# Draining each layer with one whole-width ReLU on ScalarE and one segmented sum on VectorE

### What does this kernel compute?

```python
e = stack([tbl_f[ids[:, f]] for f in range(32)], axis=1)        # 512 x 32 x 64
def _cin_layer(h, h0, W, b):
    x = einsum('bhd,bmd,ohm->bod', h, h0, W.reshape(128, Hn, 32)) + b[None, :, None]
    return relu(x)
x1 = _cin_layer(e, e, W1, b1)                                   # Hn = 32
direct2 = _cin_layer(x1[:, :64], e, W2, b2)                     # Hn = 64
z = sum(concatenate([x1[:, 64:], direct2], axis=1), axis=-1)    # 512 x 192
h = concatenate([z, dense_ctx], axis=1)
h = maximum(h @ W_top1 + b_top1, 0)
h = maximum(h @ W_top2 + b_top2, 0)
y = h @ W_top3
```

### What does the change do?

Each drain was sixteen activations, one for each sample, which applied the ReLU and summed the sample's columns at once. Now ScalarE applies one ReLU to all 1,024 columns, and VectorE sums the columns of every sample in one reduction, `sum1` after layer 1 and `sum2` after layer 2. In VectorE's order, `sum2(t - 1)` stands between `products1(t + 1, 1)` and `products2(t, 1)`, and `sum1(t + 1)` between `products2(t, 6)` and `products2(t, 7)`. `s_x2`, on which TensorE waits before layer 2, now comes from `sum2`; the next ReLU into `x1` waits for `sum1` of the unit before.

```diff
@@ -148,7 +149,8 @@
         s_same_ps = sem("s_same_ps")
         s_xa_ps = [sem(f"s_xa_ps{i}") for i in range(A_ARR)]
         s_mult1, s_mult2 = sem("s_mult1"), sem("s_mult2")
-        s_x1, s_x2 = sem("s_x1"), sem("s_x2")
+        s_x1, s_z1 = sem("s_x1"), sem("s_z1")
+        s_relu2, s_x2 = sem("s_relu2"), sem("s_x2")
         s_top1, s_t1, s_top2, s_t2 = sem("s_top1"), sem("s_t1"), sem("s_top2"), sem("s_t2")
         s_y_ps, s_y, s_out = sem("s_y_ps"), sem("s_y"), sem("s_out")
 
@@ -310,6 +312,7 @@
                     stored(t + 2)
                     load_layer1(t + 2)
                 else:
+                    sp.wait_ge(s_z1, U)
                     sp.dma_start(z1[0:(CTX - 1) * HSTEP + 1:HSTEP], ctxT).then_inc(s_ctx, 16)
                     for dst, src in ((wt1z1_sb, wt1z1), (wt1z2_sb, wt1z2), (wt2_sb, wt2)):
                         sp.dma_start(dst, src).then_inc(s_head, 16)
@@ -387,6 +390,16 @@
                 nc.vector.tensor_tensor(rest_dve[:, nth(u, RESTS_DVE, q) % REST_DVE_RING, :], feat2[:, feat_slot(u, q), :],
                                         part[:, part_slot(u, q), :].bitcast(F32), ALU.subtract).then_inc(s_rest_dve, 1)
 
+            def sum1(u):
+                dve.wait_ge(s_x1, u + 1)
+                nc.vector.tensor_reduce(z1[:, u * UB:(u + 1) * UB], x1[:].rearrange("p (b d) -> p b d", d=D),
+                                        AXIS.X, ALU.add).then_inc(s_z1, 1)
+
+            def sum2(u):
+                dve.wait_ge(s_relu2, u + 1)
+                nc.vector.tensor_reduce(z2[:, u * UB:(u + 1) * UB], x2_ps[:].rearrange("p (b d) -> p b d", d=D),
+                                        AXIS.X, ALU.add).then_inc(s_x2, 1)
+
             dve.wait_ge(s_w1, 64)
             nc.vector.tensor_tensor(w1_sb[:], w1_sb[:], w1b_sb, ALU.add).then_inc(s_w1_ready, 1)
             nc.vector.tensor_tensor(w1x_sum[:], w1x_sb[:, 0], w1x_sb[:, 1], ALU.add).then_inc(s_w1_ready, 1)
@@ -403,6 +416,7 @@
             products_far(0)
             split_far(0)
             layer1(1)
+            sum1(0)
             for t in range(U):
                 if 1 <= t < U - 1:
                     products1(t + 1, 0)
@@ -410,6 +424,8 @@
                 if 1 <= t < U - 1:
                     products_far(t + 1)
                     products1(t + 1, 1)
+                if t >= 1:
+                    sum2(t - 1)
                 products2(t, 1)
                 if 1 <= t < U - 1:
                     split_far(t + 1)
@@ -418,8 +434,11 @@
                 products2(t, 4)
                 products2(t, 5)
                 products2(t, 6)
+                if t + 1 < U:
+                    sum1(t + 1)
                 products2(t, 7)
                 form_rest(t, 15)
+            sum2(U - 1)
             for h, cols in enumerate(HEAD_PARTS):
                 dve.wait_ge(s_y_ps, h + 1)
                 nc.vector.tensor_copy(y_sb[:, cols], y_ps[h]).then_inc(s_y, 1)
@@ -462,27 +481,17 @@
                     act.wait_ge(s_pair2, half2(u - 2, 1))
                 nc.scalar.activation(same_ps, same[:, u % SS], ACT.Copy).then_inc(s_same_ps, 1)
 
-            def drain1(u, samples):
+            def drain1(u):
                 act.wait_ge(s_mult1, (u + 1) * len(MULT1))
                 if u >= 1:
+                    act.wait_ge(s_z1, u)
                     for i in range(A_ARR):
                         act.wait_ge(s_xa[i], u * 16)
-                ps = x1_ps if u else first_ps
-                for b in samples:
-                    cols = slice(b * D, (b + 1) * D)
-                    last = nc.scalar.activation(x1[:, cols], ps[:, cols], ACT.Relu, bias=b1_sb[:],
-                                                accum_out=z1[:, u * UB + b:u * UB + b + 1])
-                if UB - 1 in samples:
-                    last.then_inc(s_x1, 1)
-
-            def drain2(u, samples):
+                nc.scalar.activation(x1[:], (x1_ps if u else first_ps)[:], ACT.Relu, bias=b1_sb[:]).then_inc(s_x1, 1)
+
+            def drain2(u):
                 act.wait_ge(s_mult2, (u + 1) * len(MULTS))
-                for b in samples:
-                    cols = slice(b * D, (b + 1) * D)
-                    last = nc.scalar.activation(x2_ps[:, cols], x2_ps[:, cols], ACT.Relu, bias=b2_sb[:],
-                                                accum_out=z2[:, u * UB + b:u * UB + b + 1])
-                if UB - 1 in samples:
-                    last.then_inc(s_x2, 1)
+                nc.scalar.activation(x2_ps[:], x2_ps[:], ACT.Relu, bias=b2_sb[:]).then_inc(s_relu2, 1)
 
             def relu_top1(h):
                 cols = HEAD_PARTS[h]
@@ -519,7 +528,7 @@
             round_far(0)
             sides_early(1)
             copy_same(1)
-            drain1(0, range(UB))
+            drain1(0)
             act.wait_ge(s_x1, 1)
             for i in range(A_ARR):
                 act.dma_start(xa[:, i, :], xa_src(x1, i)).then_inc(s_xa[i], 16)
@@ -531,12 +540,12 @@
                     round_far(t + 1)
                 copy_xa(t, 1)
                 if t >= 1:
-                    drain2(t - 1, range(UB))
+                    drain2(t - 1)
                 round_part(t, 2)
                 round_part(t, 4)
                 round_part(t, 6)
                 if t + 1 < U:
-                    drain1(t + 1, range(UB))
+                    drain1(t + 1)
                 round_part(t, 8)
                 round_part(t, 10)
                 round_part(t, 12)
@@ -547,7 +556,7 @@
                     copy_xa(t + 1, 0)
                 round_part(t, 14)
             act.wait_ge(s_head, 16 * HEAD_LOADS)
-            drain2(U - 1, range(UB))
+            drain2(U - 1)
             relu_top1(0)
             relu_top1(1)
             relu_top2(0)
@@ -670,7 +679,7 @@
                 layer2(t)
             pe.wait_ge(s_head, 16 * HEAD_LOADS)
             pe.wait_ge(s_ctx, 16)
-            pe.wait_ge(s_x1, U)
+            pe.wait_ge(s_z1, U)
             pe.wait_ge(s_pair2, half2(U - 1, 0))
             pe.wait_ge(s_pair2, half2(U - 1, 1))
             top1(0, U - 2)
```

More of the change, by code:

```diff
@@ L6 @@
 ALU = mybir.AluOpType
+AXIS = mybir.AxisListType
 ACT = mybir.ActivationFunctionType
```

### Where does the old version spend its time?

The page is one execution under the profiler, slowest core; times in us unless marked ns, Lnnn a source line. Parts: engine busy times, 40 slices in busy tenths (PEclk is TensorE's granted clock), DMA queues, the critical chain, the costliest instruction groups (busy, mean ns, idle before and its releaser), DMA issues.

```text
span 1091.8 us, 11847 instructions
## 1 busy us (share of the span) xinstructions
PE 1051.1 (96%) x3272; PEld 607.9 (56%) x3272; DVE 850.6 (78%) x426; ACT 712.5 (65%) x2477; POOL 731.0 (67%) x389
## 2 busy tenths in 40 slices
PE   2599999999999999999999999999999999999989
PEld 1265555556555555655555565555565555556545
DVE  3588888888888888888888888888888888888740
ACT  0466777766676766677676667777666777766643
POOL 6267676767767666766766676776677676756660
PEclk9799999999999999999999999999999999999989
DMA  7866555566645566655556665555676555566200
GB/s 226 319 239 241 175 186 184 204 246 241 224 170 187 183 223 246 236 210 173 186 188 237 245 236 192 179 187 191 246 246 233 176 185 183 207 231 232 78 1 1
DMA packets 76647, 217.57 MB, mean 199 GB/s; under 512 B 11923, under 2 KB 20372, under 8 KB 76580
## 3 DMA queue, kind: packets, MB, share of 16 engines
q1 hardware_dynamic: 71124, 210.12, 53.6%
q0 software_dynamic: 4096, 4.20, 1.6%
q10 hardware_dynamic: 1360, 2.49, 0.6%
HBM read 174.82 MB, written 8.39 MB: 168 GB/s over the span
## 4 chain that ended last, share of the span: by engine, by line
PE 95%; DMA 2%; POOL 1%; ACTq 0%; ACT 0%; issue 0%; DVE 0%; SPq 0%; DVEq 0%
PE x_ps L560 93%; DMA x_sides<-rows 1%; PE x_ps L567 1%; PE x_ps L651 1%; POOL gathered L209 1%; DMA gathered<-in_table,idx 0%; ACT x_ps L482 0%; ACTq L511 0%; PE xa_ps L640 0%; PE xa_ps L639 0%; DVE feat L339 0%; DMA offs_sb<-in_offs 0%; PE x_ps L659 0%; ACTq L503 0%; DVE feat_x L351 0%
## 5 line engine op out<-in xcount | busy, mean ns | idle before, releaser
L216 POOL TENSOR_TENSOR rest_pool<-feat,part 128x1024 fp32r<-128x1024 f32 x256 | 606.2, 2380 | 295.5 <-ACT part L444 262.6
L381 DVE TENSOR_TENSOR feat<-xa_ps,roll 128x2048 f32<-128x2048 f32 x256 | 582.1, 2284 | 146.5 <-PE x_ps L560 146.5
L560 PE MATMUL x_ps<-feat,w_sb 128*128 128x512 f32 x1392 | 646.8, 598 | 17.0 <-DVE feat L339 12.1
L444 ACT ACTIVATE part<-feat 128x1024 fp32r<-128x1024 f32 x288 | 305.9, 1087 | 260.4 <-DVE feat L381 260.4
L560 PEld LDWEIGHTS x_ps<-feat,w_sb 128*128 128x128 f32 x1392 | 262.0, 190 | 258.6 <-issue 221.4
L560 PE MATMUL x_ps<-part,w_part 128*128 128x512 f32 x576 | 271.5, 552 | 0.0
L560 PE MATMUL x_ps<-part,w_rest 128*128 128x512 f32 x576 | 180.4, 394 | 0.0
L560 PEld LDWEIGHTS x_ps<-part,w_part 128*128 128x128 f32 x576 | 109.4, 190 | 113.4 <-issue 107.5
L482 ACT ACTIVATE x_ps<-x_ps,b_sb 128x64 f32<-128x64 f32 x512 | 150.0, 323 | 34.2 <-PE x_ps L560 34.2
L560 PE MATMUL x_ps<-rest_pool,w_part 128*128 128x512 f32 x512 | 160.3, 394 | 0.0
L209 POOL DMA_INDIRECT gathered<-in_table,idx x128 | 124.2, 970 | 34.6 <-issue 30.2
(11 more groups left out here) (36 smaller groups left out, 145.9 us busy)
## 6 DMA issues: line engine op xcount, KB each, us to landing
roll<-rows SPq DMA_DIRECT2D x256, 512.0 KB, 8.0
xa<-x SPq DMA_DIRECT2D x62, 512.0 KB, 5.4
same<-rows SPq DMA_DIRECT2D x32, 512.0 KB, 4.2
x_sides<-rows SPq DMA_DIRECT2D x120, 128.0 KB, 5.4
rows<-gathered SPq DMA_DIRECT2D x61, 128.0 KB, 1.8
gathered<-in_table,idx POOLq DMA_INDIRECT x128, 3.8
x_sides<-rows ACTq DMA_DIRECT2D x8, 128.0 KB, 6.3
xa<-x ACTq DMA_DIRECT2D x2, 512.0 KB, 7.9
```

Source lines behind the costliest of these rows:

```text
L216: nc.gpsimd.tensor_tensor(rest_pool[:, nth(u, RESTS_POOL, q) % REST_POOL_RING, :], feat2[:, feat_slot(u, q), :], part[:, part_slot(u, q), ...
L381: nc.vector.tensor_tensor(feat2[:, slot:slot + 2, :], xa_ps[:, i].unsqueeze(1).to_broadcast([P, 2, N]), roll[:, u % BS, j:j + 2, :], ALU.m ...
L444: nc.scalar.activation(part[:, slot:slot + len(tiles), :], feat2[:, feat:feat + len(tiles), :], ACT.Copy).then_inc(s_part, len(tiles))
L560: last = nc.tensor.matmul(ps[:, c * BANK:(c + 1) * BANK], w, x[:, c * BANK:(c + 1) * BANK], start=start, stop=stop)
```

### What were the times without the change?

| what | value |
|---|---|
| time, median of 3 (lowest to highest) | 1092.1 us (1091.86 to 1092.76) |
| time of the profiled execution | 1093.59 us |
| its span | 1091.8 us |
| TensorE busy | 1051.1 us, 96% |
| VectorE busy | 850.6 us, 78% |
| ScalarE busy | 712.5 us, 65% |
| GpSimd busy | 731.0 us, 67% |
| share of TensorE in the chain that ended last | 95% |
| drain of layer 2 (L482): 512 activations + 512 accumulator reads | 150.0 + 124.8 us |
| drain of layer 1 (L473): 496 activations + 496 accumulator reads | 146.7 + 121.2 us |

### What did the forecast say?

TensorE was taken to bound the kernel: 1092.1 us, plus 49.5 (about 1.65 us standing still in each of 30 turns), less 7 at the edges, made 1134.6. It predicted 1135 us, 8 times in 10 between 1122 and 1150.

### Did it help?

Run time stayed within half a per cent, up by 0.3%.

The changed kernel takes 1095.63 us (median of 20 runs, 1092.79 to 1097.29) against 1092.03 us before (20 runs, 1090.18 to 1093.9). The ratio is 1.003, 95% interval [1.0023, 1.0038]: slower by 3.6 us, where 43 us were forecast. The profiled execution took 1095.66 us, its span is 1093.8 us.

A forecast was written before the change was run, and what follows sets the result against it.

The forecast's parts named there:

- its sign: Whole kernel: slower by over 0.2%, chance 0.93; within 0.2% 0.02; faster by over 0.2% 0.05.
- The chain of waits: VectorE, each middle turn: after the ReLU (527.43) and sum, products2(t, 1) starts about 528.6, split_far 530.8; split_x ready about 533.1.
- the length of `split_far`: VectorE, each middle turn: split_far taken as 2.27 us, so split_x comes about 533.1 and TensorE stands still about 1.65 us.
- The edges: Run's ends: shorter drains give back 2.5 us ahead of the last unit's layer 2, 2.5 last drain, 2 first layer's.
- The other side: Middle turns: ReLU and sum take 1.65 us less, split_x arrives in time, about 1085 us; chance of faster 0.05.
- its edge: Start of the run: the shorter drain of the first layer was estimated to gain 2 us.

### Why was the prediction right in its sign and wrong in its size?

**The main cause of the 3.6 us** is that VectorE, in its fixed order, waits for TensorE's layer 2 and the ReLU before it may sum, and behind that wait stand a pair of products and `split_far`, the VectorE instruction that writes the tile `split_x` for TensorE's next layer 1. TensorE gets `split_x` 0.22 us late in each of 30 turns, 6.5 us; 2.9 us come back at the last unit. With the sum moved behind `split_far` and nothing else changed, TensorE's turn (from one pass on `split_x` to the next) fell from 32.27 to 32.05 us, as before the change, and the kernel took 1087.5 us, less than the 1092 before the change.

**The chain of waits was right.** I put the start of `split_far`, behind the ReLU, the sum and a product pair, 4.6 us after layer 1's first matmul; measured 4.66 (527.65 to 532.31). The estimates for the ReLU (1.03, measured 1.09) and the sum (1.15 from half a product of 2,048 elements, measured 1.14 from start to start) held.

**The step that failed was the length of `split_far`.** I forecast that TensorE would stand still for 1.65 us in each of 30 turns, 49.5 us, and it stood still for 0.22 us, 6.5 in all. In that sum I took 2.27 us from the profile before as what the instruction takes, and moved it to a new time unchanged. It takes 0.74; the other 1.53 us were a wait for GpSimd, shown as its own duration. 1.53 x 30 = 46 us, where the forecast stall was 43 us too long; some 2 of the 3 us between them are that `split_far` started 0.07 us later than forecast. The profile before gave the hint: 512 elements took as long as 2,048 in the product pair ahead of it (2.27 and 2.28 us), the same line's shortest run was 0.74, and a VectorE product of 512 elements a little earlier in that turn took 0.68:

```profile
521.71 0.68 DVE L351 TENSOR_TENSOR feat_x<-x_sides 128x512 f32<-128x512 f32 x1
```

Three runs show what sets it. With a GpSimd subtraction added at its new place it took 1.47 us and the kernel 1114.9 us; with GpSimd held back in the kernel before, it fell from 2.29 to 0.73 us at its old place, beside the same ScalarE drain; and with the sum moved, at its old place again beside GpSimd, it took 2.52.

The Trainium skill has the rule, in "SBUF — State Buffer", section "SBUF: two separate sides": VectorE and GpSimd share a pair of ports to SBUF under an exclusive lock, which an instruction of VectorE with two SBUF inputs contends for only against a GpSimd instruction that reads SBUF; whichever starts first has it until it ends, and the other blocks fully. The traces here agree: in three kernels (before the change, with the GpSimd subtraction added, and with the sum moved) `split_far`, with both tensors in SBUF, the on-chip memory, ended 0.56 us after GpSimd's subtraction in each of the 28 turns in which it started beside one (528.42 to 528.98 in one of them). The product pairs, which have one input in PSUM, TensorE's output memory, kept their length beside such subtractions too: before the change all of them took 2.27 to 2.29 us, the one from 535.72 for instance inside a run of subtractions from 532.26 to 539.30.

**The edges were over-counted.** I gave them 7 us, 2.5 ahead of the last unit, 2.5 for the last drain and 2 for the first layer's; they were worth 2.9. The wait ahead of the last unit fell by 2.48 us (2.5 forecast), and TensorE's first matmuls behind it ran a little faster. The last drain gave nothing: TensorE does the first matmuls of the head for the earlier units meanwhile, and from there to the end it is 20.92 us before and 20.94 after. Nor did the first layer's drain: from TensorE's first matmul to the first `split_x` pass of unit 1 it is 29.50 us before and 29.73 after. What VectorE waits for there is a load into `x_sides` (10.69 us before, 10.14 after), not the drain.

**The other side.** The way to "not slower" that I named needed a ReLU and a sum that are 1.65 us shorter together. They weren't; 1.5 us of that came from `split_far`, which I hadn't doubted. So the sign held by little: had TensorE's wait been 0.12 us shorter in each turn, the gain at the last unit would have made up for it. That a forecast of 1.65 us for a wait of 0.22 got the direction right was in part luck.

**What layer 1's half does** the forecast left out but for its edge. It isn't neutral: with layer 2 changed alone the kernel took 1118.4 us. The long drain of layer 1 lets GpSimd's subtractions bunch beside one of VectorE's, which then took 2.80 us and not 1.22; with GpSimd held back there as well, it took 1.23 and the kernel 1106.8 us. Some of what was left came from loads that SyncE issues only after the drain: VectorE waited 24.6 us for them in that run. How the remainder divides stays open.

### What carries over to other kernels?

When an instruction moves to another time, its duration in the old profile moves with it only if nothing held it there: compare its elements with those of its neighbours, and its median with its shortest run, before the number goes into a sum. When work is handed to an engine that runs in a fixed order, look first at what stands behind it in that order, and put a sum whose input comes late behind the work that the busiest engine needs next. Here that one move turned 3.6 us lost into about 4.6 us gained.

### What did the runs show of the hardware?

- A VectorE instruction that is held by GpSimd shows no idle time before it: the wait is inside its own duration. The same 512 elements took 0.74, 1.47, 2.27 and 2.52 us, by how much of GpSimd's subtraction was still to run: in 28 turns of each of three kernels the instruction ended 0.56 us after the subtraction. GpSimd is held in turn: with the sum moved, a second subtraction followed at once (at 527.71, with `split_far` running until 528.31), and it took 2.81 to 2.83 us in those 28 turns, the one before it 2.37.
- GpSimd subtracted 1,792 elements of the weight tile from themselves in 3.18 us, and 1,024 elements of two different tensors in 2.36. I had scaled the second to 4.1 us for the first; the two forms don't have one price per element.
- One ReLU over 1,024 columns took 1.09 us on ScalarE; sixteen of 64 columns with their accumulator reads, one every 0.29 us, took about 4.65. One segmented sum of 1,024 columns took 1.23 us on VectorE.
- After TensorE had stood idle for 4.92 us ahead of the last unit, its next four matmuls took 3.78 us, and four like them 1.88 later on: the 1.2 GHz level against that of 2.4. After 2.44 us of idle time they took 3.50. The granted clock from 10 us ahead of the restart to 10 us behind it was 0.83 before and 0.91 after, and the stretch behind the restart was 0.43 us shorter.
